# Two attentions reordered and the 4-bit feed-forward rebuilt, in a kernel of two transformer blocks

## The chip, the cores and the metric

One NeuronCore of a Trainium2 chip runs the whole program. The metric is device microseconds of one launch, here the median of three. The engines are TensorE (PE in the profile, with PEld its weight loads), VectorE (DVE), ScalarE (ACT), GpSimd (POOL) and SyncE (SP), which only issues transfers. Each works through its own instructions in the order written; semaphores tie them together.

## The reference, cut to what matters

Eight batches of 256 tokens, width 128, go through two blocks with modulated LayerNorms. Block 0: full attention over 16 heads of width 8, then a mixture of 16 experts with a shared expert. Block 1: an attention that picks one block of 32 keys out of eight, then a feed-forward whose activations and weights are rounded to 4 bits in blocks of 16. All arrays are float32.

```python
h = layernorm(x) * (1 + ca) + sa;  x = x + ga * attention0(h)          # softmax(q k^T / sqrt(8)) v, 16 heads
h = layernorm(x) * (1 + cb) + sb;  x = x + gb * (shared(h) + experts(h))
h = layernorm(x) * (1 + ca) + sa;  x = x + ga * block_attention(h)     # one key block of 32 per query block
h = layernorm(x) * (1 + cb) + sb;  x = x + gb * ffn4(h)                # second set of modulation rows
def q4(x):   # blocks of 16
    scale = maximum(max(abs(xb)) / 6, 1e-12)
    return round_to_grid(abs(xb / scale)) * sign(xb) * scale           # grid 0 .5 1 1.5 2 3 4 6
ffn4(h) = q4(silu(q4(h) @ q4(wg).T) * (q4(h) @ q4(wu).T)) @ q4(wd).T   # width 352
```

## The kernel before, in words

The tokens lie as 16 tiles of 128 rows, two to a batch. Every engine has its order of work written out by hand in Python loops; waits are on counting semaphores.

**First attention** (`pe_attention`, `act_attention`, `dve_attention`). A batch has four groups of four head pairs. For each pair TensorE computes the scores twice: "natural" ones (`nat_half`, L749), from which VectorE takes row maxima (L944) one batch ahead, and transposed ones (`t_half`, L758), which ScalarE turns into exponentials (`act_exp`, L1019) in a ring of twelve `prob` buffers. Four head pairs lie on the four groups of 32 rows of the array. `pe_scores_1` and `pe_scores_2` interleave t halves and natural halves; `pe_values` (L845) multiplies the exponentials by the values. Three banks hold t scores, three natural ones. In the last batch no natural scores are left and the same order issues the t halves alone. The last four `prob` buffers are the staging tiles `qk_c`, from which SyncE copies the heads to their padded places (`sp_heads`, L408, eight copies for each of four chunks); `act_exp` therefore waits at fill 8 for chunk 2's copies and at fill 10 for chunk 3's. `sp_rows` (L415) brings each batch's maxima to the padded queries.

**Between** lie the shared expert, router and experts, then the gates' rows of the second block (`pe_mod_kind`, L259, `act_mod_kind`, L268), the transposes of the 4-bit weights, and the second block's first LayerNorm (L326).

**Second attention** (`pe_blocks`, `act_blocks`, `dve_blocks`, `pool_blocks`). Step s of a software pipeline does scores of batch s (L1533), block maxima and subtraction (L1660, L1664), exponentials (L1618), transposes of them for s-1 (L1542), values of tiles 2s+2 and 2s+3 (L1519, masked by VectorE at L1652), the weighted product (L1555), normalisation (L1672, L1676), and for s-2 the output's transpose and projection (L1564, L1573), then the gate (L1683) and the addition on GpSimd (L1716). Keys of two batches (L1508, spread by four ScalarE copies, L1613) and values share one bank, `B_KV`.

**Feed-forward** (`pe_ffn`, `act_ffn`, `dve_ffn`, `pool_ffn`), eight pairs of tiles. It begins when all statistics of the third LayerNorm are there: fold on VectorE, root on GpSimd for all 16 tiles at once (L301). Each pair is normalised by ScalarE (L1937), transposed (`x_T`, L1864), modulated (L1945), transposed back into PSUM (`h_back`, L1872). VectorE takes block maxima (L2027), scales (L2042), reciprocals (L2045) and products (L2048); ScalarE makes a "magic" number from them (L1952, L1954) and VectorE (L2061) and GpSimd (L2075, L2080) subtract it twice and scale. TensorE transposes (L1881) and multiplies by gate and up (L1890); silu (L1966), the gated product (L2033), and the same rounding for 704 columns (L2038, L2053, L1972, L1974, L2067, L2085, L2090), transposes (L1901), the down product (L1910) and the addition (L2013). Step s of VectorE holds the rounding of h for pair s and of the activations for pair s-2. Transfers out are issued by SyncE for each pair added.

## Time and profile before

| what | value |
|---|---|
| runs | 495.5, 496.91, 494.38 us; median 495.5 |
| profiled execution | 494.56 us; its span, first to last instruction, 492.8 us |
| granted TensorE clock, mean | 0.888 |
| busy share | PE 79%, PEld 50%, DVE 60%, ACT 46%, POOL 33% |
| chain that ended last | PE 59%, DVE 17%, ACT 9%, issue 6%, DMA 4%, POOL 2% |
| costliest group | L944 DVE maxima, 128 of 687 ns, 82.9 us |
| next | L749 PE 84.0 us, L758 PE 79.5 us, L1019 ACT 70.0 us |

The stages, from the timeline: first attention to about 182 us, shared expert and router to 246, experts and their return to 303, LayerNorm and block choice to 325, second attention to 401, feed-forward to the end. Shares of busy time are means over stages with different limits; what a change is worth is read from the stage it is in.

### The profile page before, as it was taken

To read this page: it belongs to the slowest core of one execution; us is meant where nothing else is said; L and a number is where in the kernel's file an instruction comes from. 1 tells how busy PE (TensorE), PEld (TensorE's weight loads), DVE (VectorE), ACT (ScalarE), POOL (GpSimd) and SP (SyncE) were. 2 spreads that over 40 slices of the span, in tenths; PEclk is the share of its full clock that TensorE was granted. 3 is DMA by queue.
4 is the path that set the end of the run, shared out by engine and by line. 5 is a ranking of instruction groups with operands and counts; after the bars stand their busy time and mean duration, and the time that the engine had idled before them with its cause. 6 is when DMAs were issued, how large, how long until landed. Compare 5 with 4: busy or idle time off the path is not lost.

```text
span 492.8 us, 10895 instructions
## 1 busy us (share of the span) xinstructions
PE 391.7 (79%) x4184; PEld 245.3 (50%) x4184; DVE 296.4 (60%) x680; ACT 224.3 (46%) x455; POOL 162.9 (33%) x227
## 2 busy tenths in 40 slices
PE   3787979999999997999899972474999626657775
PEld 2453635555555554765556662133666523345545
DVE  6554637777778325368745557444677632778751
ACT  4412536666666653441133352323554415576541
POOL 4720000153245436027347772200011132354622
PEclk9977679999999999699999998559899955999975
DMA  5423201120221293001223102000000000000000
GB/s 155 58 29 49 38 9 53 50 53 3 73 72 51 55 325 100 0 12 48 70 80 91 48 2 85 0 1 1 5 4 4 3 2 0 0 11 12 21 23 21
DMA packets 21689, 21.14 MB, mean 43 GB/s; under 512 B 2983, under 2 KB 16043, under 8 KB 21640
## 3 DMA queue, kind: packets, MB, share of 16 engines
q1 hardware_dynamic: 20136, 18.35, 14.8%
q0 software_dynamic: 1504, 2.12, 1.3%
q8 instruction: 34, 0.56, 0.5%
q14 instruction: 15, 0.12, 0.1%
HBM read 12.80 MB, written 6.27 MB: 39 GB/s over the span
## 4 chain that ended last, share of the span: by engine, by line
PE 59%; DVE 17%; ACT 9%; issue 6%; DMA 4%; POOL 2%; SPq 2%; DVEq 0%; ACTq 0%; POOLq 0%
PE ps L758 10%; PE ps L845 7%; PE ps L749 7%; PE ps L1354 4%; PE ps L1217 3%; DMA arena<-arena 2%; PE ps L1519 2%; PE ps L1890 2%; SPq L408 2%; PE ps L1369 2%; PE ps L1228 2%; PE ps L1910 2%; DVE arena L1269 2%; PE ps L1533 1%; PE ps L1502 1%
## 5 line engine op out<-in xcount | busy, mean ns | idle before, releaser
L944 DVE TENSOR_REDUCE arena<-ps 128x2 f32<-128x512 f32 x128 | 82.9, 687 | 45.0 <-PE ps L749 44.4
L1019 ACT ACTIVATE arena<-ps 128x512 f32<-128x512 f32 x128 | 70.0, 594 | 48.5 <-PE ps L758 44.7
L749 PE MATMUL ps<-arena 32*128 32x256 f32 x512 | 84.0, 434 | 3.7 <-DMA arena<-arena 1.9
L758 PE MATMUL ps<-arena 32*128 32x256 f32 x512 | 79.5, 424 | 3.5 <-ACT arena L1019 2.6
L758 PEld LDWEIGHTS ps<-arena 32*128 32x128 f32 x512 | 48.7, 196 | 27.1 <-issue 22.6
L749 PEld LDWEIGHTS ps<-arena 32*128 32x128 f32 x512 | 53.2, 200 | 9.7 <-DVE arena L944 3.4
L845 PE MATMUL ps<-arena 128*9 128x256 f32 (+1 forms) x512 | 41.1, 395 | 0.0
L1182 POOL DMA_INDIRECT routed<-arena x31 | 32.9, 1061 | 21.6 <-DVE arena L1411 12.1
L1716 POOL TENSOR_TENSOR x<-x,arena 128x256 f32<-128x256 f32 x8 | 5.8, 725 | 82.5 <-DVE arena L1683 82.5
L1217 PE MATMUL ps<-hT,weights 128*128 128x512 f32 x64 | 32.8, 646 | 0.0
L1890 PE MATMUL ps<-wmod,arena 128*128 128x352 f32 x64 | 25.9, 557 | 4.4 <-ACT arena L1960 3.6
L493 POOL TENSOR_TENSOR x<-x,xn 128x256 f32<-128x256 f32 x8 | 5.8, 730 | 64.8 <-DMA xn<-mod_rows 64.8
L1174 POOL DMA_INDIRECT slots<-arena x16 | 16.7, 1045 | 26.6 <-DVE arena L1161 22.0
L1910 PE MATMUL ps<-weights,arena 128*128 128x128 f32 (+1 forms) x96 | 15.8, 325 | 10.6 <-ACT arena L1983 10.6
L1354 PE MATMUL ps<-weights,arena 128*128 x62 | 21.4, 427 | 2.7 <-issue 1.0
L1519 PE MATMUL ps<-wattn,h 128*32 128x128 f32 x512 | 17.3, 275 | 6.7 <-ACT arena L1613 3.6
L496 POOL TENSOR_TENSOR x<-x,arena 128x256 f32<-128x256 f32 x8 | 5.8, 728 | 49.7 <-DVE arena L970 49.7
L1228 PEld LDWEIGHTS ps<-weights,arena 128*128 128x128 f32 x128 | 16.3, 196 | 11.8 <-DVE arena L1269 10.1
L1228 PE MATMUL ps<-weights,arena 128*128 128x128 f32 x128 | 18.0, 287 | 5.1 <-DVE arena L1269 5.1
L1255 ACT ACTIVATE arena<-ps 128x512 f32<-128x512 f32 x16 | 9.4, 596 | 27.7 <-PE ps L1217 27.7
L1407 DVE TENSOR_TENSOR arena<-arena,ps 128x128 f32<-128x128 f32 x31 | 8.9, 288 | 19.9 <-ACT arena L1383 19.9
L1389 ACT ACTIVATE arena<-ps 128x128 f32<-128x128 f32 x31 | 8.6, 277 | 26.3 <-PE ps L1362 26.3
(283 smaller groups left out, 803.3 us busy)
## 6 DMA issues: line engine op xcount, KB each, us to landing
arena<-arena SPq DMA_DIRECT2D x34, 64.0 KB
slots<-zeros SPq DMA_DIRECT2D x8, 258.0 KB, 8.9
arena<-slots SPq DMA_DIRECT2D x16, 129.0 KB, 2.2
bc<-mod_rows SPq DMA_DIRECT2D x8, 256.0 KB, 3.1
weights<-in_wgu SPq DMA_DIRECT2D x8, 256.0 KB, 3.8
x<-in_x SPq DMA_DIRECT2D x4, 256.0 KB, 4.8
...
```

What stands on the lines that cost most here:

```text
L749: return pe.matmul(NAT_BANK[(4 * group + j) % 3][:, qt * SEQ:(qt + 1) * SEQ], qp[32 * r_:32 * r_ + 32, b // 2, g, at + qt * P:at + (qt + 1 ...
L758: return pe.matmul(T_BANK[(4 * group + r_) % 3][:, kt * SEQ:(kt + 1) * SEQ], kp[32 * r_:32 * r_ + 32, b // 2, g, at + kt * P:at + (kt + 1) ...
L845: mm = pe.matmul(ps_pv[32 * r_:32 * r_ + wide, hf * SEQ:(hf + 1) * SEQ], v[:, TPB * b + kt, 4 * hf + r_, :], prob[(4 * group + r_) % 12][: ...
L944: dve.tensor_reduce(by_head[:, :, NAT_ROWS[j], g2], NAT_BANK[fill % 3].rearrange("p (t k) -> p t k", t=TPB), AX_X, ALU.max).then_inc(s["na ...
L1019: act.activation(prob[fill % 12], T_BANK[fill % 3], ACT.Exp, scale=SCALE).then_inc(s["exp"], 1)
L1182: pool.indirect_dma_start(y_dram, bass.IndirectOffsetOnAxis(ap=slot_token[:, t, :], axis=0), ex_y[:, t, :], None, bounds_check=TOK - 1, oo ...
L1217: mm = pe.matmul(ps_t[f % 2][:, a * 512:(a + 1) * 512], w_sh[:, a, f * P:(f + 1) * P], hT[:, 512 * c:512 * (c + 1)], start=True, stop=True)
L1228: mm = pe.matmul(ps_pv[:, k * P:(k + 1) * P], shT[f][:, k * P:(k + 1) * P], w_shd[:, f, :], start=f == 0 and k == 0, stop=f == FT - 1, ski ...
L1354: pe.matmul(G_BANK[p], slot_T[p], w_gu[:, ds(numbers[t], 1), :].rearrange("p n f -> p (n f)"), start=True, stop=True).then_inc(m["gu_mm"], 1)
L1519: mm = pe.matmul(B_KV[32 * a:32 * a + 32, i * P:(i + 1) * P], h_sel[:, at:at + BLK], wattn[1][:, 2, :], start=True, stop=True)
L1890: mm = pe.matmul(FGU[:, n, a, 0:W1], xT[t % 2][:, n * P:(n + 1) * P], wuT[:, a * W1:(a + 1) * W1], start=True, stop=True)
L1910: mm = pe.matmul(F_Y[:, n, :], aT[t % 2][0:w, n, c, :], wdT[0:w, t, c, :], start=c == 0, stop=c == 2)
```

## The change

1. *First attention.* The ring of `prob` buffers has ten entries instead of twelve, so `act_exp` no longer waits for chunk 3's copies; it waits for the value products of the group that last read the buffer. In the last batch a group's eight t halves are issued together, alternating over the four row groups, and the t scores use six banks (`t_bank`).
2. *Modulation rows.* `pe_mod_kind` and `act_mod_kind` also run for kinds SB and CB, between the experts and the weights' transposes.
3. *Second attention.* Values are made per batch: 32 x 4 products of 32 columns, only the columns of the heads that the partition group keeps, and one masking product on VectorE (with `vmask4`; `vmask` and its copy are gone). On TensorE `project` moves from s-2 to s-3 and ahead of `prob_T`; on VectorE `softmax` comes before `gate`, and `normalise` before `next_stats`.
4. *Third LayerNorm.* VectorE folds each batch's statistics with `bn_aggr` inside the second attention. For batches 0 to 4 GpSimd takes root and offset, ScalarE normalises (step s-5), GpSimd multiplies and adds the modulation rows. For batches 5 to 7 the root is taken together at the end, and VectorE normalises and modulates after its step 1 (`dve_ln3_tail`).
5. *Feed-forward.* `normal`, `modulate`, `x_T` and `h_back` are gone: h is read from SBUF (`h_pair`). `q_T` has two banks. The scaling (L2042 before) is a `scalar_tensor_tensor` against a broadcast constant `f_floor`. `h_sum` moves from VectorE to GpSimd. `a_sum` is done one step later, last but for the addition; `a_out` on GpSimd, and `a_T` and `down` on TensorE (s-5), follow.

```diff
-prob = [r.take(512) for _ in range(8)] + [qk_c[side][c] for c in range(2) for side in range(2)]
+prob = [r.take(512) for _ in range(8)] + [qk_c[side][0] for side in range(2)]
...
+LAST = 16 * (NB - 1)
+LAST_BANK = [T_BANK[1], NAT_BANK[2], NAT_BANK[0], T_BANK[2], T_BANK[0], NAT_BANK[1]]
+
+def t_bank(fill):
+    return T_BANK[fill % 3] if fill < LAST else LAST_BANK[(fill - LAST) % 6]
+
...
+    if fill in (LAST + 1, LAST + 2, LAST + 5):
+        pe.wait_ge(s["nat_read"], {1: 16 * NB - 2, 2: 16 * NB - 1, 5: 16 * NB}[fill - LAST])
+    elif fill >= LAST + 6:
+        pe.wait_ge(s["exp"], fill - 5)
+    elif fill >= LAST:
+        pe.wait_ge(s["exp"], {0: LAST - 2, 3: LAST - 1, 4: LAST}[fill - LAST])
+    elif fill >= 3:
         pe.wait_ge(s["exp"], fill - 2)
...
-    if group:
+    if 0 < group <= 4 * (NB - 1):
         t_half(pe, group - 1, 3, 1)
-        if nat - 1 < 4 * NB:
-            nat_half(pe, nat - 1, 3, 1)
-    if group == 4 * NB:
+        nat_half(pe, nat - 1, 3, 1)
+    if not more:
+        for half_ in range(2):
+            for r_ in range(4):
+                t_half(pe, group, r_, half_)
         return
     t_half(pe, group, 0, 0)
...
+    if nat >= 4 * NB:
+        return
...
         act.wait_ge(s["loaded"][2], 16 * 8)
-    if fill == 10:
-        act.wait_ge(s["loaded"][3], 16 * 8)
     act.wait_ge(s["t_mm"], fill + 1)
-    if group >= 3:
-        act.wait_ge(s["pv"], group - 2)
-    act.activation(prob[fill % 12], T_BANK[fill % 3], ACT.Exp, scale=SCALE).then_inc(s["exp"], 1)
+    if fill >= 10:
+        act.wait_ge(s["pv"], (fill - 10) // 4 + 1)
+    act.activation(prob[fill % 10], t_bank(fill), ACT.Exp, scale=SCALE).then_inc(s["exp"], 1)
 
...
+    def values(b):
+        if b % 2 == 0:
+            pe.wait_ge(m["k_exp"], 4 * (b // 2) + 4)
         else:
-            pe.wait_ge(m["v_exp"], t)
-        for i in range(BPT):
-            at = t * P + i * BLK
+            pe.wait_ge(m["v_exp"], b)
...
+        for i in range(NBLK):
+            at = b * SEQ + i * BLK
...
             for a in range(4):
-                mm = pe.matmul(B_KV[32 * a:32 * a + 32, i * P:(i + 1) * P], h_sel[:, at:at + BLK],
-                               wattn[1][:, 2, :], start=True, stop=True)
+                mm = pe.matmul(B_KV[32 * a:32 * a + 32, i * 32:(i + 1) * 32], h_sel[:, at:at + BLK],
+                               wv_by[:, :, a, :], start=True, stop=True)
         mm.then_inc(m["v_mm"], 1)
+
+    wv_by = wattn[1][:, 2, :].rearrange("p (r h d) -> p r h d", r=4, h=4)
...
-        pe.wait_ge(m["v_exp"], 2 * b + 2)
+        pe.wait_ge(m["v_exp"], b + 1)
...
-    values(1)
-    for s in range(NB + 2):
+    for s in range(NB + 3):
         if s < NB:
             scores(s)
+        if 0 <= s - 3 < NB:
+            project(s - 3)
         if 0 <= s - 1 < NB:
             prob_T(s - 1)
         if s + 1 < NB:
-            values(2 * s + 2)
+            values(s + 1)
         if 0 <= s - 2 < NB:
             out_T(s - 2)
         if 0 <= s - 1 < NB:
             weighted(s - 1)
-        if s + 1 < NB:
-            values(2 * s + 3)
-        if 0 <= s - 2 < NB:
-            project(s - 2)
...
     for s in range(NB + 2):
+        if 0 <= s - 5 < LN3_LAST:
+            act_ln3_normalise(act, s - 5)
...
+    def values(b):
+        dve.wait_ge(m["v_mm"], b + 1)
+        shape = [P, NBLK * 4, 4, DH]
+        dst = vexp[:, b * NBLK:(b + 1) * NBLK, :].rearrange("p n (r h c) -> p (n r) h c", r=4, h=4)[:, :, :, 0:DH]
+        src = B_KV[:, 0:NBLK * 32].rearrange("p (n d) -> p n d", d=DH)
+        dve.tensor_tensor(dst, src.unsqueeze(2).to_broadcast(shape),
+                          vmask4.unsqueeze(1).unsqueeze(3).to_broadcast(shape), ALU.mult).then_inc(m["v_exp"], 1)
...
+        dve_ln3_fold(dve, b)
...
     values(0)
-    values(1)
     for s in range(NB + 4):
+        if s < NB:
+            softmax(s)
         if 0 <= s - 3 < NB:
             gate(s - 3)
-        if s < NB:
-            softmax(s)
         if s + 1 < NB:
-            values(2 * s + 2)
+            values(s + 1)
+        if 0 <= s - 1 < NB:
+            normalise(s - 1)
         if 0 <= s - 4 < NB:
             next_stats(s - 4)
-        if 0 <= s - 1 < NB:
-            normalise(s - 1)
-        if s + 1 < NB:
-            values(2 * s + 3)
...
-
-ffn = sems("ffn", "loaded w_step wq wT_mm wT diag wd_mm wdT ready xhat xT_mm hT h_mm max inv h_norm h_sq h_magic "
+        if 0 <= b - 2 < LN3_LAST:
+            ln3_modulate(pool, b - 2)
+        if 0 <= b - 1 < LN3_LAST:
+            pool_ln3_root(pool, TPB * (b - 1), TPB)
...
+def dve_ln3_fold(dve, b):
+    for t in range(TPB * b, TPB * b + TPB):
+        dve.wait_ge(ln[3]["stat"], ln[3]["stat0"] + t + 1)
+        dve.bn_aggr(lnt[:, 1:7:5, t], stats[:, t, :]).then_inc(ffn["fold"], 1)
+
+def pool_ln3_root(pool, t0, tiles_):
+    f, ts = ffn, slice(t0, t0 + tiles_)
+    n = LN3_ROOT * (t0 // TPB)
+    pool.wait_ge(f["fold"], t0 + tiles_)
+    pool.tensor_scalar(lnt[:, 6, ts], lnt[:, 6, ts], EPS, None, ALU.add).then_inc(f["root"], 1)
+    pool.wait_ge(f["root"], n + 1)
+    pool.tensor_tensor(lnt[:, 7, ts], lnt[:, 6, ts], half[:, ts], op=ALU.pow).then_inc(f["root"], 1)
+
+def pool_ln3_offsets(pool, b):
+    f = ffn
+    pool.wait_ge(f["root"], LN3_ROOT * b + 2)
+    for t in range(TPB * b, TPB * b + TPB):
+        pool.tensor_scalar(lnt[:, 0, t:t + 1], lnt[:, 1, t:t + 1], lnt[:, 7, t:t + 1], -1.0,
+                           ALU.mult, ALU.mult).then_inc(f["root"], 1)
+
+def act_ln3_normalise(act, b):
+    f = ffn
+    act.wait_ge(f["root"], LN3_ROOT * (b + 1))
+    for t in range(TPB * b, TPB * b + TPB):
+        act.activation(h[:, t, :], x[:, t, :], ACT.Identity, bias=lnt[:, 0, t:t + 1], scale=lnt[:, 7, t:t + 1])\
+           .then_inc(f["xhat"], 1)
+
+def dve_ln3_normalise(dve, b):
+    dve.wait_ge(ffn["root"], LN3_ROOT * LN3_LAST + 2)
+    for t in range(TPB * b, TPB * b + TPB):
+        dve.tensor_scalar(h[:, t, :], x[:, t, :], lnt[:, 1, t:t + 1], lnt[:, 7, t:t + 1],
+                          ALU.subtract, ALU.mult).then_inc(ffn["xhat"], 1)
+
+def ln3_modulate(eng, b, nb=1):
+    f = ffn
+    hb = h[:, TPB * b:TPB * (b + nb), :].rearrange("p (b t) e -> p b t e", t=TPB)
+    spread = lambda kind: bc[:, b:b + nb, kind, :].unsqueeze(2).to_broadcast([P, nb, TPB, P])
+    eng.wait_ge(f["xhat"], TPB * (b + nb))
+    eng.tensor_tensor(hb, hb, spread(2), op=ALU.mult).then_inc(f["scaled"], nb)
+    eng.wait_ge(f["scaled"], b + nb)
+    eng.tensor_tensor(hb, hb, spread(1), op=ALU.add).then_inc(f["h"], nb)
+
+def dve_ln3_tail(dve):
+    for b in range(LN3_LAST, NB):
+        dve_ln3_normalise(dve, b)
+    ln3_modulate(dve, LN3_LAST, NB - LN3_LAST)
...
-    x_T(0)
-    h_back(0)
-    for s in range(NPAIR + 4):
-        if s + 1 < NPAIR:
-            x_T(s + 1)
-        if 0 <= s - 1 < NPAIR:
+    for s in range(1, NPAIR + 5):
+        if s - 1 < NPAIR:
             q_T(s - 1)
+        if 0 <= s - 5 < NPAIR:
+            a_T(s - 5)
+        if s - 1 < NPAIR:
             gate_up(s - 1)
-        if s + 1 < NPAIR:
-            h_back(s + 1)
-        if 0 <= s - 3 < NPAIR:
-            a_T(s - 3)
-            down(s - 3)
+        if 0 <= s - 5 < NPAIR:
+            down(s - 5)
...
-    act.wait_ge(f["ready"], 2)
-    normal(0)
-    normal(1)
-    modulate(0)
-    for s in range(NPAIR + 4):
-        if s + 1 < NPAIR:
-            modulate(s + 1)
-        if s + 2 < NPAIR:
-            normal(s + 2)
+    act.wait_ge(f["base"], 1)
+    for s in range(NPAIR + 5):
         if 0 <= s - 1 < NPAIR:
             q_T(s - 1)
+        if 0 <= s - 5 < NPAIR:
+            a_T(s - 5)
         if s < NPAIR:
             h_magic_(s)
+        if 0 <= s - 1 < NPAIR:
+            silu(s - 1)
         if 0 <= s - 2 < NPAIR:
             a_magic(s - 2)
-        if 0 <= s - 1 < NPAIR:
-            silu(s - 1)
-        if 0 <= s - 3 < NPAIR:
-            a_T(s - 3)
...
-    dve.wait_ge(ln[3]["root"], ln[3]["root0"] + 1)
-    dve.scalar_tensor_tensor(nmr, lnt[:, 1, :], -1.0, lnt[:, 7, :], ALU.mult, ALU.mult).then_inc(f["ready"], 1)
-    for s in range(NPAIR + 4):
...
-            dve.tensor_scalar(f_scale[q][:, cols], f_max[q][:, cols], 1.0 / 6.0, 1e-12, ALU.mult, ALU.max)\
+            least = f_floor.to_broadcast([P, cols.stop - cols.start])
+            dve.scalar_tensor_tensor(f_scale[q][:, cols], f_max[q][:, cols], 1.0 / 6.0, least, ALU.mult, ALU.max)\
                .then_inc(f["inv"], 1)
...
             if with_h:
-                dve.scalar_tensor_tensor(blocks_of(h_norm[h % 3]), blocks_of(F_H), SHRINK, widen(f_inv[q][:, HB]),
-                                         ALU.mult, ALU.mult).then_inc(f["h_norm"], 1)
+                if h_ >= 3:
+                    dve.wait_ge(f["hq"], h_ - 2)
+                dve.scalar_tensor_tensor(blocks_of(h_norm[h_ % 3]), blocks_of(h_pair(h_)), SHRINK,
+                                         widen(f_inv[q][:, HB]), ALU.mult, ALU.mult).then_inc(f["h_norm"], 1)
...
             if with_a:
-                if a >= 2:
-                    dve.wait_ge(f["a_sum"], a - 1)
                 dve.scalar_tensor_tensor(blocks_of(f_norm[a % 2]), blocks_of(f_act[a % 2]), SHRINK,
                                          widen(f_inv[q][:, AB]), ALU.mult, ALU.mult).then_inc(f["a_norm"], 1)
-        if 0 <= s - 4 < NPAIR:
-            add(s - 4)
-        if with_h:
-            dve.wait_ge(f["h_magic"], h + 1)
-            if h >= 3:
-                dve.wait_ge(f["hq"], h - 2)
-            dve.tensor_tensor(h_sum[h % 3], h_magic[h % 2], h_norm[h % 3], ALU.subtract)\
-               .then_inc(f["h_sum"], 1)
-        if with_a:
-            dve.wait_ge(f["a_magic"], a + 1)
-            if a >= 2:
-                dve.wait_ge(f["aq"], a - 1)
-            dve.tensor_tensor(f_sum[a % 2], f_magic[a % 2], f_norm[a % 2], ALU.subtract)\
-               .then_inc(f["a_sum"], 1)
+        if 0 <= s - 3 < NPAIR:
+            a_sum(s - 3)
+        if s == 1:
+            dve_ln3_tail(dve)
+        if 0 <= s - 5 < NPAIR:
+            add(s - 5)
 
...
     def h_out(t):
+        pool.wait_ge(f["h_magic"], t + 1)
+        pool.wait_ge(f["h_norm"], t + 1)
+        pool.tensor_tensor(h_sum[t % 3], h_magic[t % 2], h_norm[t % 3], op=ALU.subtract).then_inc(f["h_sum"], 1)
         pool.wait_ge(f["h_sum"], t + 1)
         pool.tensor_tensor(h_sum[t % 3], h_magic[t % 2], h_sum[t % 3], op=ALU.subtract)\
...
-    pool.memset(f_base, BASE).then_inc(f["ready"], 1)
-    for s in range(NPAIR + 2):
+    pool.memset(f_base, BASE).then_inc(f["base"], 1)
+    pool.memset(f_floor, 1e-12).then_inc(f["base"], 1)
+    for s in range(NPAIR + 3):
         if s < NPAIR:
             h_out(s)
-        if s >= 2:
-            a_out(s - 2)
+        if s >= 3:
+            a_out(s - 3)
```

## Rows read from the trace of the kernel before

**Rows 1.** Busy time of each engine by stretch; columns as the first line names them.
```profile
core 0: us, PE busy (x) PEld busy (x) DVE busy (x) ACT busy (x) POOL busy (x), PEclk, DMA share, GB/s
66.00:68.00 2.00, 2.00 (x16) 0.62 (x16) 0.00 (x0) 0.53 (x2) 0.00 (x0) 0.50 0.02 4
...
442.72:450.52 7.80, 5.74 (x32) 4.15 (x32) 6.50 (x11) 5.54 (x11) 4.20 (x5) 1.00 0.07 18
352.82:366.32 13.50, 12.61 (x415) 9.30 (x416) 9.98 (x15) 7.02 (x10) 1.23 (x2) 1.00 0.02 4
```
**Rows 2.** Timeline of ScalarE after 61 us: start, us, instruction, idle before and releaser.
```profile
64.73 0.60 ACT L1019 ACTIVATE arena<-ps 128x512 f32<-128x512 f32 x1 [3.77 <-DMA arena<-arena]
```
**Rows 3.** Timeline of TensorE after that stall.
```profile
66.53 1.04 PE L845 MATMUL ps<-arena 128*9 128x256 f32 x8
...
72.02 0.63 PE L845 MATMUL ps<-arena 128*25 128x256 f32 x8
```
**Rows 4.** Timeline of the last batch of the first attention.
```profile
173.18 0.63 PE L845 MATMUL ps<-arena 128*25 128x256 f32 x8
...
173.74 1.13 PE L758 MATMUL ps<-arena 32*128 32x256 f32 x8
174.47 1.09 ACT L1019 ACTIVATE arena<-ps 128x512 f32<-128x512 f32 x2 [0.54 <-PE ps L758]
...
174.80 0.62 PE L845 MATMUL ps<-arena 128*9 128x256 f32 x8
```
**Rows 5.** Timeline around the modulation rows and the LayerNorm transposes.
```profile
288.33 2.05 PE L259 MATMUL ps<-ident,modc 128*128 128x128 f32 x16 [0.38 <-DVE arena L1411]
...
313.46 1.32 PE L326 MATMUL ps<-ident,xn 128*128 128x128 f32 x4 [13.96 <-DVE xn L312]
```
**Rows 6.** Timeline of the second attention: value and weighted products, block maxima.
```profile
349.86 0.77 PE L1555 MATMUL ps<-arena 128*32 128x36 f32 x64
...
350.70 1.08 PE L1519 MATMUL ps<-wattn,h 128*32 128x128 f32 x32
...
352.82 1.23 DVE L1660 TENSOR_REDUCE arena<-ps 128x32 f32<-128x1024 f32 x1 [0.28 <-PE ps L1533]
...
366.32 1.22 DVE L1660 TENSOR_REDUCE arena<-ps 128x32 f32<-128x1024 f32 x1 [0.57 <-PE ps L1533]
```
**Rows 7.** Groups of instructions by line and form, two stretches: busy, mean ns, idle before.
```profile
L1652 DVE TENSOR_TENSOR arena<-ps,arena 128x512 f32<-128x512 f32 x16 | 11.0, 688 | 9.3 <-PE ps L1519 8.6
L273 DVE BATCH_NORM_STATS2 stats<-x 128x6 f32<-128x128 f32 x16 | 3.8, 280 | 0.4 <-POOL x L1716 0.4
...
L1937 ACT ACTIVATE arena<-x,arena,lnt 128x128 f32<-128x128 f32 x16 | 6.9, 484 | 7.5 <-DVE arena L2016 7.5
```
**Rows 8.** Timeline of the feed-forward: the small scaling alone, and beside GpSimd.
```profile
421.98 0.20 DVE L2042 TENSOR_SCALAR arena<-arena 128x60 f32<-128x60 f32 x1
...
428.54 1.39 POOL L2090 TENSOR_TENSOR arena<-arena 128x704 f32<-128x704 f32 x1
428.94 1.03 DVE L2042 TENSOR_SCALAR arena<-arena 128x60 f32<-128x60 f32 x1
```
**Rows 9.** Timeline and, last line, the durations (min/median/max) of the subtraction L2067.
```profile
425.49 0.62 POOL L2080 TENSOR_TENSOR arena<-arena 128x256 f32<-128x256 f32 x1
...
425.82 1.03 DVE L2067 TENSOR_TENSOR arena<-arena 128x704 f32<-128x704 bf16 x1 [1.17 <-ACT arena L1974]
...
L2067 DVE TENSOR_TENSOR arena<-arena x8: 894/1034/1045, 425.8 to 480.2; 128x704 f32<-128x704 bf16 x8
```
**Rows 10.** Timeline of the feed-forward: root, first block maximum, first and last gate product.
```profile
402.28 2.92 POOL L301 TENSOR_TENSOR lnt<-lnt,half 128x16 f32<-128x16 f32 x1 [1.78 <-DVE lnt L296]
...
408.51 0.42 DVE L2027 TENSOR_REDUCE arena<-ps 128x16 f32<-128x256 f32 x1 [3.11 <-PE ps L1872]
...
420.13 0.89 DVE L2033 TENSOR_TENSOR arena<-arena,ps 128x704 f32<-128x704 f32 x1
...
474.99 0.89 DVE L2033 TENSOR_TENSOR arena<-arena,ps 128x704 f32<-128x704 f32 x1 [1.94 <-ACT arena L1966]
```

128 lines of the change are left out of this document (45 added, 83 removed).

## The prediction

> **What bounds the kernel now.** I read busy times by stretch first [rows 1]. In the first attention (to 182 us) TensorE is the queue that everything follows. In the second, over the two batches from 352.82 to 366.32 us, it is busy 12.61 of 13.50 us, VectorE 9.98, ScalarE 7.02 [rows 1]: TensorE is nearly full, and in the gaps it waits for the shared key/value bank. The feed-forward is different. From one product of gate and up to the next there are 7.80 us, in which VectorE is busy 6.50, TensorE 5.74, ScalarE 5.54, GpSimd 4.20 [rows 1]. Part of VectorE's 6.50 is no work: see part 5.
>
> Then I read the timeline at four places: the stall of the first attention at 61 us [rows 2, 3], its last batch [rows 4], the second attention [rows 6], the feed-forward [rows 8 to 10]; rows 7 give single durations.
>
> **1. The wait for chunk 3 in `act_exp`.** Exponential 10 waits for the eight copies of chunk 3 because its buffer is one that they read. ScalarE stands still 3.77 us until 64.73 [rows 2]. With a ring of ten buffers it waits only for chunk 2 and for group 0's value products, which come before it on TensorE. TensorE ran one phase of 1.06 us on [rows 4] and then stood behind this exponential, 2.7 us. There is a second cost: the granted clock of the stretch 66 to 68 us is 0.50, the lower level (1.2 GHz), after that stall, and the value products take 1.04 us instead of 0.63 [rows 1, 3]. From 66.53 to 72.02 two half groups pass in 5.49 us [rows 3]; at full clock one takes 1.62 us [rows 4], so 2.25 us more are lost, and I estimate another 0.6 in the half group before. If the stall goes, so does the slow stretch: 5.6 us. What is late next is the row transfer for batch 1. It is now issued about 4 us sooner, while the chunk 3 copies are still in flight, and can land at 65 to 66 us where TensorE wants it at 64.9. I take off 0.4. Bounds: 2.7 (the clock falls anyway) and 6.1. Taken: **5.2**. The ring of ten costs nothing later: exponential 4g+2 now waits for the value products of group g-2, which TensorE's order puts ahead of the scores it reads.
>
> **2. Last batch of the first attention.** Now every half group issues four score halves, two of them on the same 32 rows of the array, in 1.13 us, though the natural scores that used to run beside them are gone; values follow in 0.63, pitch 1.62 [rows 4]. In the rewritten loop all eight halves of a group go at once, over four row groups and six banks. In earlier batches eight halves (four of each kind) need the time that four need here, so I price eight at the 1.06 us between 173.74 and 174.80 [rows 4] and save one such phase in each of four groups: 4.2 us. ScalarE's sixteen exponentials then stand closer: 1.09 us a pair [rows 4], 2.2 a group, beside 2.2 on TensorE; o_out and oT_out fall in between. I take off 0.6 for that. Taken **3.6**, between 1.5 (ScalarE takes the rest) and 4.2. The stage behind it starts from TensorE's queue and shifts as a whole.
>
> **3. Extra rows of the modulation, two kinds.** Each is 16 more matmul records on TensorE as in the present row, 2.05 us, and two copies on ScalarE: 4.1 us more before the weights' transposes. TensorE is idle 13.96 us before the LayerNorm transposes at 313.46 [rows 5], which hides it. Cost 0; 4.1 if that idle time were gone.
>
> **4. Second attention.** Per batch the values took two tile groups of 1.08 us on TensorE [rows 6] and two VectorE products of 0.688 [rows 7]. Now there are 64 records of 32 columns, nearly the shape of L1555, whose 64 take 0.77 us, and one product of 1024 elements, as L1660's 1.23 us [rows 6]. Over two batches TensorE: 12.61 - 4 x 1.08 + 2 x 0.77 = 9.8. VectorE: 9.98 - 4 x 0.69 + 2 x 1.23 + 4 aggregations = 10.4 (an aggregation is not in the trace: between 0 and the 0.28 of a statistics instruction [rows 7]; I take 0.2, as it reads six numbers). ScalarE gets four normalisations of 0.48 [rows 7]: 8.9. So VectorE is the next bound, at 5.2 us a batch. Not all of it is reached: the keys of the next chunk wait for both products of the chunk before, and at s = 5 ScalarE must normalise batch 0 before it makes the keys, some 2 us. I take 5.9 against today's 6.75 ((366.32 - 352.82)/2 [rows 6]): seven steps x 0.85 = 6.0. The first scores need one value group ahead of them instead of two: 2.0. The tail, with project one step later, -0.5. Taken **7.5**, bounds 2 and 11. GpSimd, busy 1.23 us in two batches today [rows 1], gets two operations of the size of its addition and five small ones a batch, some 3 us; they hide beside VectorE's 5.2.
>
> **5. The feed-forward.** *Start.* Today the root (402.28, 2.92 us), a normalisation, two transposes and a modulation stand before the first block maximum at 408.51; the first gate product comes at 420.13, 11.6 us later, behind a gate/up at the lower clock [rows 10]. Now batches 0 to 4 are ready when the stage begins, and the root covers 6 of 16 columns: between 1.1 (6/16) and 2.9 us, taken 1.4. VectorE starts at about 403.1, 5.4 earlier. From there the chain is today's, plus 0.6 because h_sum is slower on GpSimd and three steps share it: **4.8** us earlier at the gate product. VectorE's tail for batches 5 to 7 lies in the wait for that gate/up.
>
> *Steps.* VectorE's small scaling of 60 columns takes 0.20 us alone (421.98), but 1.03 when GpSimd works: it ends at 429.97, where GpSimd's multiplication ends at 429.93 [rows 8]. In the new form it has two tensor inputs instead. The wait of 1.16 us for the magic number goes (the sum comes a step later), and h_sum moves to GpSimd. VectorE's own work is then 6.50 - 0.83 - 0.42 = 5.3, GpSimd's 4.20 + 0.67 = 4.87, TensorE's under 5.74. But VectorE's two-input subtraction L2067, started at 425.82, also ends late: 1.03 us, its fastest 0.894; GpSimd had been busy until 426.11 [rows 9], and 426.11 plus 704 elements at one a cycle gives its end. So two inputs in SBUF wait for GpSimd too. The new step has four such instructions: scale, h product (h came from PSUM before), a product, a sum: 2.4 us together. If they and GpSimd's 4.87 exclude each other, the step is no less than 6.7 to 7.3. The nearest row is that of L2067, so I take 7.1. Laid out in order, the seven intervals between gate products are 4.9, 5.9, 6.1 (GpSimd still half loaded) and four of 7.1: 45.3 us against 474.99 - 420.13 = 54.9 [rows 10]. Saved **9.6**.
>
> The Trainium skill (SBUF — State Buffer, Who interferes with whom) says that a Vector instruction with two SBUF inputs contends with a GpSimd instruction that reads SBUF, and that the later one waits for the whole of the other. This speaks against swapping the scaling for a two-input form. By this rule the step would be the 7.1 above; read as holding for plain subtractions only, it would be 6.0. The trace agrees for L2067 (1.03 against 0.894) and shows no two-input scalar_tensor_tensor beside GpSimd.
>
> *Tail.* From the last gate product to the end of the span are 492.8 - 474.99 = 17.8 us [rows 10]. Now the sum of pair 6 comes behind the last product, so GpSimd's work for pairs 6 and 7 stands in a row, and TensorE's transposes and down products for 5, 6, 7 follow one after another through one bank: 1 us longer at full clock, 4.3 at the lower one. Cost **2.7**.
>
> **Sum.** 5.2 + 3.6 + 7.5 + 4.8 + 9.6 - 2.7 = 28.0. The profiled execution took 494.56 us (span 492.8, 1.8 around it): 466.6. The median of 495.5 is 0.9 above that execution, so the median forecast is **467.5**. A measurement of this kernel can tell about 0.5%, 2.5 us, from no change.
>
> **Rivals.**
> - *The lock spares scalar_tensor_tensor.* For it: L2067 is a plain subtraction, the only kind seen. Then only the a sum waits, and TensorE (5.74 less two transposes of 0.4, plus hand-overs) sets about 6.0: 4 x 1.1 less, 463; with a TensorE that keeps its full clock in the tail, 459. Chance 0.20.
> - *The second attention keeps its pace.* ScalarE normalises before it makes keys and copies, so TensorE waits for it instead of for the bank; GpSimd's chain add, modulate, root, offsets feeds that. For it: of 13.5 us a pair of batches ScalarE has 4.6 left after the 1.9 added, and the order is fixed. A step of 6.75 again: 6 us lost and 1 to 2 in the start: 475. Chance 0.20.
> - *The first stall moves instead of going.* The row transfer queues behind the chunk copies until they are all in; TensorE stops for it and the clock falls as before. 472.7. For it: eight 64 KB transfers are in flight; against: only 8 KB are wanted. Chance 0.08.
> - *Slower: the feed-forward goes one engine at a time.* Each product feeds GpSimd through ScalarE, and each GpSimd operation holds off the next VectorE one. Wholly serial, a step is 5.3 + 4.87 and some nine hand-overs of 0.1: 11.0, eight steps x 3.9 = 31 us more, 498.7. It decides from a step of 10.6 us. Against it: today products read from PSUM run beside GpSimd unharmed. Chance 0.03.
>
> **How the numbers follow.** My forecast's case has 0.47 with 462 to 473; the rivals 0.20, 0.20, 0.08, 0.03; 0.02 for several gains failing together so that it ends level. Leaving out the ends gives 457 to 481. Faster by over 0.5%: 0.95; within: 0.02; slower: 0.03.
>
> **What would show it.** ScalarE's 3.77 us before exponential 10 is gone, and the clock of 66 to 68 us is 1.00; rows of the first attention after it stand 5 us earlier. The last batch takes 11 to 12 us instead of 15. L1660's spacing falls from 6.75 to about 5.9. In the feed-forward the scaling of 60 columns is short when GpSimd is idle and stretched when it works; if it is always 0.2, the second case holds. The h and a products, today constant, show two lengths. A step under 6.2 or over 8 would prove the lock reading wrong; a spacing of L1660 of 6.5 or more, the second attention's.

## The result, and the profile of the changed kernel

The changed kernel takes 480.5 us (median of 4 runs, 476.1 to 482.5) beside 495.05 of the kernel before in the same session: ratio 0.9688, 95% interval 0.9608 to 0.9768. The forecast was 467.5, the range 457 to 481: the direction is right, but the gain is 15 us where I had 28, and the range holds by half a microsecond only: two of the four runs, 482.1 and 482.5 us, lie outside it. Runs of one kernel spread here by 2 to 11 us with the mean granted clock (norm_last below: 465.1 us at 0.910, 475.9 at 0.874); ratios use only runs within 1.5% of their kernel's fastest, medians use all, and the profiled executions of blocks_values, norm_last and nl_old_values are longer than that. So each part is read from its own stretch of a profiled execution.

The profiled execution took 482.11 us (span 480.3) against 494.56 (492.8): 12.5 less. The spans fall apart as follows; the ends of each stretch are first and last starts of groups of instructions of one line. Of the changed kernel (durations in ns, then first and last start):

```profile
L1023 ACT ACTIVATE arena<-ps x128: 570/597/616, 53.1 to 173.4; 128x512 f32<-128x512 f32 x128
L1663 DVE TENSOR_REDUCE arena<-ps x8: 1211/1225/1225, 329.1 to 379.5; 128x32 f32<-128x1024 f32 x8
L1717 POOL TENSOR_TENSOR x<-x,arena x8: 722/728/744, 351.7 to 396.4; 128x256 f32<-128x256 f32 x8
L2052 DVE TENSOR_TENSOR arena<-arena,ps x8: 877/883/890, 410.4 to 455.2; 128x704 f32<-128x704 f32 x8
```

And of the kernel before, the same four (exponentials, score maxima, additions to x, gate products):

```profile
L1019 ACT ACTIVATE arena<-ps x128: 569/597/597, 50.6 to 180.3; 128x512 f32<-128x512 f32 x128
L1660 DVE TENSOR_REDUCE arena<-ps x8: 1224/1224/1225, 339.2 to 386.8; 128x32 f32<-128x1024 f32 x8
L1716 POOL TENSOR_TENSOR x<-x,arena x8: 721/724/732, 358.3 to 399.8; 128x256 f32<-128x256 f32 x8
L2033 DVE TENSOR_TENSOR arena<-arena,ps x8: 872/874/890, 420.1 to 475.0; 128x704 f32<-128x704 f32 x8
```

| stretch | before | after | change | predicted |
|---|---|---|---|---|
| to the first exponential | 50.6 | 53.1 | +2.5 | 0 |
| first attention, to its last exponential | 129.7 | 120.3 | -9.4 | -8.8 |
| to the first score maximum of the second | 158.9 | 155.7 | -3.2 | -2.0 |
| its seven steps | 47.6 | 50.4 | +2.8 | -6.0 |
| last maximum to last addition to x | 13.0 | 16.9 | +3.9 | +0.5 |
| to the first gate product | 20.3 | 14.0 | -6.3 | -4.8 |
| seven intervals between gate products | 54.9 | 44.8 | -10.1 | -9.6 |
| last gate product to the end | 17.8 | 25.1 | +7.3 | +2.7 |
| sum | | | -12.5 | -28.0 |

Two rows carry the miss: the second attention with its tail (+6.7 where I had -5.5) and the last tail. The +2.5 at the front goes with the clock of that execution. These are windows of the changed kernel (columns as in [rows 1]; second line: the slow place of before; third: one interval of the feed-forward):

```profile
28.00:36.00 8.00, 7.22 (x33) 5.31 (x34) 2.93 (x6) 1.02 (x2) 0.19 (x2) 0.50 0.12 15
66.00:68.00 2.00, 2.00 (x34) 1.25 (x30) 1.40 (x3) 1.09 (x2) 0.00 (x0) 1.00 0.01 1
442.30:448.60 6.30, 4.88 (x28) 3.78 (x28) 5.91 (x10) 4.08 (x8) 4.71 (x6) 1.00 0.07 21
```

The granted clock of 28 to 36 us is 0.50, the lower level (1.2 GHz); in the kernel before it was 0.71. In first_ring, norm_last and scale_alone below it is 0.71 and the first exponential starts at 50.6 again; in nl_shift, whose code is the same up to there, it is 0.50 and the exponential starts at 52.9. What set the clock is not shown. At 66 to 68 us the clock is now 1.00, and ScalarE's 3.77 us of standing [rows 2] are gone. An interval of the feed-forward is 6.30 us with VectorE busy 5.91, where it was 7.80 and 6.50.

The second attention of the changed kernel: timeline of step 5, and what TensorE waited for from 327 to 380 us (us in total, times, longest); below them all "issue" rows of the kernel before from 337 to 387 us:

```profile
360.29 1.13 PE L1510 MATMUL ps<-h,arena 128*128 128x512 f32 x2 [0.28 <-DVE arena L1656]
362.84 0.50 POOL L1751 TENSOR_SCALAR lnt<-lnt 128x1 f32<-128x1 f32 x2
363.37 0.88 ACT L1758 ACTIVATE h<-x,lnt 128x128 f32<-128x128 f32 x2 [3.23 <-POOL lnt L1751]
364.15 2.40 ACT L1613 ACTIVATE arena<-ps,arena 128x512 f32<-128x512 f32 x4
366.61 0.76 PE L1521 MATMUL ps<-wattn,h 128*32 128x32 f32 x64 [2.67 <-ACT arena L1613]
```
```profile
PE ps L1521 <- ACT arena L1613: 5.3, 2, 2.7
PE ps L1537 <- issue: 3.3, 3, 1.5
PE ps L1510 <- DVE arena L1656: 3.0, 2, 2.8
PE ps L1559 <- issue: 1.9, 1, 1.9
PE ps L1568 <- ACT arena L1624: 1.8, 4, 0.5
PE ps L1521 <- issue: 1.0, 1, 1.0
```
```profile
PE ps L1533 <- issue: 0.5, 1, 0.5
PE ps L1555 <- issue: 0.2, 1, 0.2
```

The keys of chunk 3 (L1510) are ready at 361.4. ScalarE, in program order, first waits for GpSimd's offsets of the third LayerNorm, normalises, and expands the keys at 364.15; TensorE stands 2.67 us for them. Unforeseen is "issue", 6.2 us in all: TensorE stops, four times of five in the middle of 64 equal products, and nothing that the profile records releases it. Before, that was 0.7 us.

### The profile page after: what moved, and what is told of

The parts are those of the page before. It is cut to its first block, busy times and chain, and to the rows that moved or that the text cites. A ratio compares the mean times of both kernels' runs of the same rounds, so it can differ in the third digit from the quotient of the medians.

```text
span 480.3 us, 10911 instructions
## 1 busy us (share of the span) xinstructions
PE 380.1 (79%) x4184; PEld 241.0 (50%) x4184; DVE 294.5 (61%) x680; ACT 220.0 (46%) x445; POOL 182.8 (38%) x266
## 4 chain that ended last, share of the span: by engine, by line
PE 62%; DVE 14%; ACT 7%; issue 7%; POOL 5%; DMA 3%; SPq 1%; DVEq 0%; ACTq 0%; POOLq 0%
PE ps L763 9%; PE ps L748 8%; PE ps L852 7%; PE ps L1358 4%; PE ps L1931 4%; PE ps L1951 2%; PE ps L1221 2%; PE ps L1373 2%; PE ps L1537 2%; DVE arena L1273 2%; PE ps L1232 2%; PE ps L1504 1%; DMA arena<-arena 1%; PE ps L1559 1%; ACT arena L1624 1%
## 5 line engine op out<-in xcount | busy, mean ns | idle before, releaser
L748 PE MATMUL ps<-arena 32*128 32x256 f32 x512 | 84.2, 439 | 2.8 <-DVE arena L950 1.6
L763 PE MATMUL ps<-arena 32*128 32x256 f32 x512 | 72.5, 415 | 0.9 <-ACT arena L740 0.9
L748 PEld LDWEIGHTS ps<-arena 32*128 32x128 f32 x512 | 53.5, 201 | 9.4 <-DVE arena L950 3.8
L763 PEld LDWEIGHTS ps<-arena 32*128 32x128 f32 x512 | 45.1, 192 | 21.5 <-issue 19.5
L852 PE MATMUL ps<-arena 128*9 128x256 f32 (+1 forms) x512 | 40.1, 387 | 0.7 <-ACT arena L1032 0.7
L1221 PE MATMUL ps<-hT,weights 128*128 128x512 f32 x64 | 31.5, 624 | 0.0
L1178 POOL DMA_INDIRECT slots<-arena x16 | 16.7, 1041 | 24.8 <-DVE arena L1165 20.3
L1358 PE MATMUL ps<-weights,arena 128*128 x62 | 22.8, 452 | 2.6 <-issue 1.0
L1931 PEld LDWEIGHTS ps<-wmod,arena 128*128 128x128 f32 x64 | 13.4, 219 | 13.8 <-ACT arena L1982 7.0
```

Of the source, the lines that this page charges most:

```text
L748: return pe.matmul(NAT_BANK[(4 * group + j) % 3][:, qt * SEQ:(qt + 1) * SEQ], qp[32 * r_:32 * r_ + 32, b // 2, g, at + qt * P:at + (qt + 1 ...
L763: return pe.matmul(t_bank(4 * group + r_)[:, kt * SEQ:(kt + 1) * SEQ], kp[32 * r_:32 * r_ + 32, b // 2, g, at + kt * P:at + (kt + 1) * P], ...
L852: mm = pe.matmul(ps_pv[32 * r_:32 * r_ + wide, hf * SEQ:(hf + 1) * SEQ], v[:, TPB * b + kt, 4 * hf + r_, :], prob[(4 * group + r_) % 10][: ...
L1178: pool.indirect_dma_start(slot_dram, bass.IndirectOffsetOnAxis(ap=pos_i[:, t:t + 1], axis=0), h_scaled[:, t, :], None).then_inc(m["scatter ...
L1221: mm = pe.matmul(ps_t[f % 2][:, a * 512:(a + 1) * 512], w_sh[:, a, f * P:(f + 1) * P], hT[:, 512 * c:512 * (c + 1)], start=True, stop=True)
L1358: pe.matmul(G_BANK[p], slot_T[p], w_gu[:, ds(numbers[t], 1), :].rearrange("p n f -> p (n f)"), start=True, stop=True).then_inc(m["gu_mm"], 1)
```

## The experiments

Medians over all runs; "before" is the kernel before on the same chip.

**first_ring**: `prob[... % 12]` with chunk 3's buffers becomes `prob[... % 10]` without them, and the wait for chunk 3 goes, on the kernel before.

> The kernel before, with part 1 of the change alone (ring of ten probability buffers, no wait for chunk 3). My sum says 5.2 us less than before, ratio 0.9895: the 3.77 us before exponential 10 go, and the slow-clock stretch at 66 to 68 us with them. Rival (the stall goes but the clock falls in that place anyway): 2.7 us less, ratio 0.9945, with a granted clock near 0.50 somewhere between 60 and 75 us.

487.6 us against 494.5, ratio 0.9868 (0.9778 to 0.9957). The trace is sharper: first to last exponential 123.8 us instead of 129.7, 5.9 less, and the granted clock is 1.00 from 60 to 75 us. My sum's case; the time alone would not exclude the rival's 0.9945.

**first_both**: the last batch over six banks, in addition (`t_half` of all four rows, both halves, in one go; the waits of the new banks).

> The kernel before, with both edits of the first attention (ring of ten, last batch over six banks). My sum says 8.8 us less, ratio 0.982; the changed kernel's trace, from first exponential to the stage behind, shows 9.4. Rival (part of the changed kernel's earlier end of the first attention comes from elsewhere in the change, or from the clock of that one execution): 6 us or less, ratio above 0.988.

485.5 us, ratio 0.982 (0.9746 to 0.9895), as my two terms had it. From first to last exponential 120.3 us, exactly that of the changed kernel: another 3.5.

**blocks_values**: the kernel before with the rebuilt values alone (order of TensorE's step, in short):

```
-  values(2s+2) ... out_T, weighted, values(2s+3), project(s-2)
+  values(s+1)  ... out_T, weighted, project(s-2)
```

> The kernel before, with only the rebuilt values of the second attention (64 products of 32 columns and one VectorE product a batch, one step of values instead of two). Theory A (the rebuild is sound, and the changed kernel lost its gain to ScalarE's normalisation): the spacing of the score maximum falls from 6.8 to about 6.0 us and the kernel is 6 to 8 us faster, ratio 0.984 to 0.988. Theory B (TensorE runs out of instructions once its products are short): TensorE stops for 1 to 2 us in the middle of groups of products with nothing to wait for, as at 343.97 and 354.14 us of the changed kernel, which it does not do in the kernel before, the spacing stays above 6.5 us, and the gain is 2 to 3 us, ratio 0.994 to 0.996.

490.9 us against 494.5, ratio 0.9915 (0.9873 to 0.9958). TensorE's longest waits from 337 to 387 us, and in the last line the busy times:

```profile
PE ps L1572 <- ACT arena L1625: 3.9, 3, 1.5
PE ps L1505 <- DVE arena L1649: 2.8, 1, 2.8
PE ps L1563 <- ACT arena L1619: 1.7, 4, 0.5
PE ps L1572 <- DVE arena L1672: 1.1, 1, 1.1
PE ps L1516 <- issue: 1.0, 1, 1.0
PE ps L1554 <- issue: 1.0, 1, 1.0
337.00:387.00 50.00, 36.17 (x1492) 25.84 (x1479) 34.47 (x46) 23.05 (x31) 3.63 (x5) 0.93 0.02 4
```

Theory B's time and spacing: seven steps 47.6 us, to the tenth what they were, though TensorE is busy 36.2 of 50 us where it was 44.0. But B's cause is only part of it (2 us of stops inside groups). The removed products had been covering a wait: the projection (L1572) needs ScalarE's copy L1625, which stands behind the 1.06 us exponential of the step, and the second tile group of values used to run meanwhile. The kernel before shows no wait there in the same stretch; now 3.9 us.

**norm_last**: the changed kernel; in ScalarE's step only (in short):

```
-  act_ln3_normalise(s-5); keys; prob_T; exp; out_T
+  keys; prob_T; exp; out_T; act_ln3_normalise(s-5)
```

> The changed kernel, with ScalarE's third-LayerNorm normalisation moved from the head of its step in the second attention to the end. Theory A (order on ScalarE): the keys' expansion at 364.15 us starts 2.8 us earlier, the copy of the last transposes 1.4 us, and with the clock that then stays up 4 to 6 us are gained on the changed kernel, 475 us or ratio 0.960 to the kernel before. Theory B (supply of instructions sets the pace): under 1.5 us, ratio 0.966 or above.

470.6 us against 494.5, ratio 0.9418 (0.9328 to 0.9508). The keys of chunk 3 now go at once (timeline; last line: all score maxima):

```profile
357.01 1.13 PE L1510 MATMUL ps<-h,arena 128*128 128x512 f32 x2 [0.28 <-DVE arena L1656]
358.17 2.43 ACT L1613 ACTIVATE arena<-ps,arena 128x512 f32<-128x512 f32 x4 [1.32 <-PE ps L1510]
L1663 DVE TENSOR_REDUCE arena<-ps x8: 1223/1224/1225, 325.6 to 371.7; 128x32 f32<-128x1024 f32 x8
```

The steps take 46.2 us here and 44.3 in nl_tail, the same code; with the normalisation first they took 50.4, and in the two other kernels here with that order (sum_in_step, scale_alone) 47.8 and 48.5. So the order is worth 3.7 us in the mean, theory A; the same code differs by 2 to 3 us from trace to trace, but the two groups do not overlap. The median fell by 10, more than the steps explain. Of its six runs three take 465.1 to 467.0 us at a mean clock of 0.901 to 0.911, three 474.2 to 476.0 at 0.874 to 0.892; what makes the difference is not shown.

**nl_shift**: norm_last with 32 small products in an idle place ahead of the loop (shortened).

```
+  for _ in range(32): pe.matmul(B_MISC[0:32, 0:32], h_sel[:, 0:32], wattn[1][:, 2, 0:32])
```

> As norm_last, with 32 more small products on TensorE (about 128 instructions, into a bank that nobody uses yet) while it waits for the first keys; nothing else is touched and they lie in idle time. Theory A (TensorE runs out of instructions, which arrive in blocks of 16 KB: after the block fetched at 343.2 us in the changed kernel it goes on at 345.83): the blocks end half a block earlier in the loop, so the stops in the middle of groups, at product 61 of 64 of the weighted values of batch 1 and after product 42 and 54 of the scores of batches 4 and 7, go to other places, or go away, and each still ends 2.2 to 2.7 us after a fetch of 16 KB. Theory B (the stops come from something at these places in the loop, such as a bank or a semaphore the profile does not show): they stay where they are. Time: within 3 us of norm_last either way.

First the stops of the changed kernel, then its instruction transfers from 340 to 348 us in 40 slices of 0.2 us (a block of 16 KB in slice 17, at 343.2, and one in slice 36, at 347.0, that no stop follows); below both, the stops of nl_shift.

```profile
343.23 0.74 PE L1559 MATMUL ps<-arena 128*32 128x36 f32 x61
345.83 0.26 PE L1559 MATMUL ps<-arena 128*32 128x36 f32 x3 [1.86 <-issue]
...
355.69 0.48 PE L1537 MATMUL ps<-arena,weights 32*32 32x128 f32 x22 [1.54 <-issue]
...
379.04 0.43 PE L1537 MATMUL ps<-arena,weights 32*32 32x128 f32 x10 [1.29 <-issue]
```
```profile
GB/s 0 0 0 0 0 0 0 0 0 0 0 0 0 0 0 0 82 0 0 0 0 0 0 0 0 0 0 0 0 0 0 0 0 0 0 82 0 0 0 0
```
```profile
338.39 1.00 PE L1537 MATMUL ps<-arena,weights 32*32 32x128 f32 x56 [1.33 <-issue]
...
356.81 0.87 PE L1537 MATMUL ps<-arena,weights 32*32 32x128 f32 x41 [0.69 <-issue]
...
364.66 0.87 PE L1546 MATMUL ps<-ident,arena 128*128 128x128 f32 x6 [1.16 <-issue]
```

The stops with 3, 22 and 10 products left stand at the same products in norm_last and nl_tail, and moved here to 56 and 41 left and into the transposes. Each ends 2.2 to 3.0 us after a block's transfer began (343.2 to 345.83; in nl_shift 336.0 to 338.39, 362.0 to 364.66). So they belong to places in TensorE's instruction stream, not in the loop: theory A. The distances say the same: counted in product records of the timeline, the stops of the changed kernel stand 127, 253, 379 and 253 apart, those of nl_shift 255, 507, 126, 253 and 127, and the two of the kernel before 126. These are one to four times 126 to 127.5, while a step of the loop has 206 records or more.

The steps take 42.1 us with 4.6 us of stops and a granted clock of 1.00 (norm_last 46.2 us at 0.87, nl_tail 44.3 at 0.92). The run times do not show this gain: 471.6 us against 493.2, ratio 0.9542 (0.9473 to 0.9611), where norm_last has 0.9418.

**nl_old_values**: norm_last with the old values (two tile groups, two VectorE products).

> As norm_last, with the old values of the second attention (two tiles of 128-column products and two VectorE products a batch). TensorE then has 2 x 1.08 instead of 0.76 us of value products a batch, for the same number of instructions. Theory A (supply of instructions sets the pace, so that shorter products only wait): no stop over 0.5 us in the middle of a group, and the score maximum's spacing is the same 6.6 us as in norm_last, or at most 0.4 longer. Theory B (engine time sets it, as my sum had it): spacing longer by 0.8 to 0.9 us a batch, 6 us in all.

488.6 us against 493.2. Its own runs spread from 480.8 to 489.1. The steps take 53.0 us (331.3 to 384.3), 6.8 more than in norm_last, 8.7 more than in nl_tail. The clock does not explain that: it is 0.97 over these steps, against 0.87 and 0.92. Theory A fell: the stops are still there (3, 22, 57 and 10 products left, 6.1 us in all), so they do not come from short products, and in this order the rebuild is worth about what my sum gave it. Beside the kernel before, this one has the new order with the old values, and the third LayerNorm (which nl_old_order below finds to cost nothing); it is 5.4 us slower in its steps, at nearly the same clock (0.97, was 0.96). So rebuild and order pay only together; that rests on one trace of each.

**nl_old_order**: norm_last with `project(s-2)` last in TensorE's step and VectorE's gating ahead of the softmax.

> As norm_last, with the old order of the second attention otherwise: the projection of batch s-2 last in TensorE's step s, and VectorE's gating ahead of the softmax. Theory A (the new order is what makes the short value products pay, as they gained nothing in the old one): the score maximum's spacing goes back from 6.3 to 6.6 us (norm_last, nl_tail) to 6.8, and the kernel is 1 to 4 us slower than norm_last. Theory B (the order is neutral or a cost, since the tail behind the last scores is 18 us in place of 13): the tail is 3 to 5 us shorter and the kernel up to 4 us faster than norm_last.

473.6 us against 493.1, ratio 0.9638 (0.9577 to 0.97). The steps take 47.1 us. That is on theory A's side, but only 1.0 more than in norm_last, and norm_last and nl_tail, the same code there, differ by 1.9. Plainer is the wait of the projection for ScalarE's copy, which is back:

```profile
PE ps L1577 <- ACT arena L1630: 3.9, 4, 1.0
```

The tail is 14.6 us against 18.3 in norm_last, but nl_tail with the new order has 14.9, so the order does not decide it. And with the third LayerNorm in the blocks the steps are 0.5 shorter than in blocks_values: last in ScalarE's step, it costs nothing.

**sum_in_step**: the changed kernel, with the rounding sum in its old step.

```
-  if 0 <= s - 3 < NPAIR: a_sum(s - 3)     # then the tail of the LayerNorm, then add(s - 5)
+  add(s - 4); a_sum(s - 2)                # GpSimd, a_T, down one step earlier too
```

> The changed kernel, with the rounding sum of the gate product back in its own step (after the addition), GpSimd, TensorE and the additions one step earlier. My prediction's terms: the step grows by most of the 1.16 us that VectorE then waits for the magic number (seven intervals, up to 8 us), and the tail after the last gate product shrinks by 2.7 us. Theory A (the tail's real price was 7.3): the tail shrinks to about 18 us, the intervals grow by about 7 us in all, and the two cancel: within 2 us of the changed kernel. Theory B (the step is held by GpSimd and TensorE, not by VectorE's wait): intervals stay at 6.3 to 6.6 us and the kernel gains 5 us or more.

483.3 us against 493.2, ratio 0.981 (0.9737 to 0.9883). Its gate products:

```profile
L2052 DVE TENSOR_TENSOR arena<-arena,ps x8: 877/878/889, 404.4 to 461.5; 128x704 f32<-128x704 f32 x8
```

The seven intervals take 57.2 us against 44.8; the end follows 19.0 us after the last, against 25.1. The late sum is worth 12.3 us in the steps and costs 6.1 in the tail. Theory A in direction, but the two do not cancel: 6 us remain in the trace, and by the ratios (0.981 against 0.9688) as well. Without it, all other edits of the feed-forward together make the steps longer than before (57.2, was 54.9).

**scale_alone**: the changed kernel with the small scaling as one-input `tensor_scalar`.

> The changed kernel, with VectorE's small scaling of block maxima back in its one-input form. Theory A (both forms wait for GpSimd: before, the one-input form took 0.20 us alone and 1.03 beside GpSimd; the two-input form takes 0.22 and 0.83 to 0.93 in the changed kernel): the same two lengths, the same intervals between gate products, within 1 us of the changed kernel. Theory B (the form matters): one length only, and the steps 0.3 us or more longer or shorter, 2 to 5 us in all.

476.8 us against 493.1, ratio 0.9683 (0.9629 to 0.9738); the changed kernel has 0.9688. Its scaling, and under it that of the changed kernel (shortest, median, longest):

```profile
L2061 DVE TENSOR_SCALAR arena<-arena x10: 175/195/652, 393.6 to 449.7; 128x60 f32<-128x60 f32 x6, 128x16 f32<-128x16 f32 x2, 128x44 f32<-128x44 f32 x2
```
```profile
L2062 DVE SCALAR_TENSOR_TENSOR arena<-arena x10: 176/261/925, 400.2 to 457.1; 128x60 f32<-128x60 f32 x6, 128x16 f32<-128x16 f32 x2, 128x44 f32<-128x44 f32 x2
```

Both forms wait now and then, neither as before (median 1030 ns): what shortened it is when it runs, not its form. The intervals take 43.6 us in sum, against 44.8: theory A, but for 0.2 us.

**nl_tail**: norm_last; pair 5 in banks 2 and 3, pair 6 in 4 and 5, pair 7 in the old ones, and the transposes of pair t+1 ahead of the down products of pair t.

> As norm_last, with the last three pairs of the feed-forward in banks of their own (those of gate and up, free by then), and each pair's transposes ahead of the down products of the pair before. Theory A (the tail is a chain through one bank: transposes 1.52, copies 1.0, products 2.93, addition 0.42, 6.0 us a pair at the lower clock, three times): from the last gate product to the end 18 to 20 us instead of 25.1, 5 to 7 us less than norm_last, 464 us. Theory B (the tail waits for GpSimd's rounding of pairs 6 and 7, to 465.8 us in the changed kernel): under 2 us less.

465.4 us against 493.2, ratio 0.9473 (0.941 to 0.9535). Its gate products, in a span of 462.1 us:

```profile
L2063 DVE TENSOR_TENSOR arena<-arena,ps x8: 877/883/890, 399.3 to 444.2; 128x704 f32<-128x704 f32 x8
```

From the last gate product to the end there are 17.9 us, against 25.4 in norm_last. Theory A. The run times do not show it against norm_last (0.9473 against 0.9418; the intervals overlap), but best (below) and nl_shift differ by the tail alone, and there the ratios are 0.9391 and 0.9542, 7.5 us. The chain it breaks, in the timeline of the changed kernel:

```profile
465.98 1.51 PE L1942 MATMUL ps<-ident,arena 128*128 128x128 f32 x6 [0.61 <-DVE x L2028]
467.53 0.60 ACT L2002 ACTIVATE arena<-ps 128x512 f32<-128x512 f32 x1 [5.14 <-PE ps L1942]
468.02 0.37 ACT L2005 ACTIVATE arena<-ps 96x256 f32<-96x256 f32 x1
...
471.42 0.42 DVE L2028 TENSOR_TENSOR x<-ps,x 128x256 f32<-128x256 f32 x1 [5.58 <-PE ps L1951]
471.99 1.52 PE L1942 MATMUL ps<-ident,arena 128*128 128x128 f32 x6 [0.61 <-DVE x L2028]
```

Each pair's transposes (1.5 us at the lower clock, 0.82 at the full one) wait for the addition of the pair before: 6.0 us a pair.

**best**: norm_last, nl_tail and nl_shift together.

> norm_last, nl_tail and nl_shift together: ScalarE normalises last in its step, the last three pairs of the feed-forward have banks of their own, and 32 small products shift TensorE's stream of instructions by half a block. Theory A (the three gains lie in different stretches and add): 4 us less than nl_tail's 465.4 where the shifted stream shortens the seven steps from 44.3 or 46.1 to 42.2, so 462 us, ratio 0.938. Theory B (a stop that goes in one place comes back in another, since the stream is as long as before): 465 us.

462.6 us against 493.1, ratio 0.9391 (0.9349 to 0.9433): 30.5 us off the kernel before in the same session, and by the ratios some 15 off the changed one. Theory A by the median; the profiled execution (467.9, the slowest of six) had steps of 44.2 us. nl_shift, best and best_filled have 43.4 in the mean, norm_last and nl_tail 45.2: some 2 us for the shift, with few executions behind it. The ratios leave its worth open: 4 us gained from nl_tail to best, 6 lost from norm_last to nl_shift.

**best_filled**: best with useless products where TensorE waits.

> As best, with useless products of 512 columns on TensorE where it waits: seven in the 10.5 us before the feed-forward's first transposes, two behind the transposes of pair 5. Theory A (what the idle time costs is the lower clock after it): the first gate/up products take 2.6 us instead of 4.1, the transposes of pair 6 0.8 instead of 1.54, and the kernel is 2 to 3 us faster than best. Theory B (the first product of the feed-forward waits for VectorE and GpSimd anyway, and the extra instructions cost stops): no faster than best, or up to 2 us slower.

463.1 us, ratio 0.9377 (0.9332 to 0.9422): no gain, theory B's time. It does not decide the question at the start: the seven filling products took 6.2 us at the full clock, ended at 391.6, and the first gate/up at 398.0 was again slow (4.49 us). The two in the tail kept the transposes of pair 6 at 0.88 us instead of 1.54, and the tail was 18.4 us, not shorter than best's 17.9.

## Why the prediction was right in direction and half the size

**Part 1, the wait for chunk 3** (5.2): right. 5.9 in the trace of first_ring; the slow stretch at 66 us went with the stall, and the row transfer did not take its place.

**Part 2, the last batch** (3.6): right. 3.5, by first_both.

**Part 3** (0): right. The 48 modulation records take 5.74 us and TensorE still idles 10.06 before the LayerNorm transposes, 13.96 before [rows 5].

**Part 4, the second attention** (7.5): this is the step that failed: its steps and tail together cost 6.7 us where I had 5.5 gained. In the prediction: "So VectorE is the next bound, at 5.2 us a batch ... I take 5.9 against today's 6.75". The first score maximum did come earlier, by 3.2 us (2.0 in blocks_values). The steps got 2.8 longer (1.3 in the mean of the three kernels with this code), not 6.0 shorter, and the tail 3.9 longer. VectorE is busy 34.6 of 53 us there and bounds nothing. I had added up engines where the loop is a chain of hand-overs.

Three things take the place of TensorE's removed time. (a) The removed products had covered ScalarE's copies; in the old order their removal gives nothing (blocks_values), and only the new order, which puts the projection a step later, makes it pay (nl_old_order, nl_old_values). (b) ScalarE's normalisation heads its step and waits for GpSimd while keys, copy and exponential queue behind it: 3.7 us. I had named it ("ScalarE must normalise batch 0 before it makes the keys, some 2 us") and then covered it with VectorE's bound. (c) The stops for instructions, 6.2 us where the kernel before had 0.7; no row of before showed a price, and how much of them the steps would have waited anyway is not shown. The clock is lower too (0.87 in the mean from 327 to 380 us; 0.97 in the same loop before, 1.00 in nl_shift), but the stops alone do not lower it: nl_old_values has 6.1 us of them at 0.97.

My rival "the second attention keeps its pace" (475 us) was the right case, and came short by the last tail. The tail behind the last maximum goes with its clock, in kernels of nearly the same code: 14.6 us at 0.98 (nl_old_order), 14.9 at 0.83 (nl_tail), 16.1 at 0.74 (nl_shift), 16.9 at 0.65 (changed kernel), 18.3 at 0.51 (norm_last), where the kernel before has 13.0 at 0.84. So even near the full clock it is 1.6 longer, where I had 0.5; what sets the clock there stays open.

**Part 5, start** (4.8): 6.3, right in kind. **Steps** (9.6): 10.1 in sum, the right sum from parts that are not mine. Intervals 4.8, 7.4, 6.9, 6.6, 6.3, 6.3, 6.6 for my 4.9, 5.9, 6.1 and four of 7.1. Two early ones carry a gate/up of 4.14 and 4.18 us at the lower clock instead of 2.6. The steady ones are shorter than the 7.1 of the exclusive reading, because not all four two-input instructions meet GpSimd: from 433 to 448 us the a product and the a sum keep their 0.88. Those that do meet it wait, the h product most plainly (timeline of the changed kernel):

```profile
438.11 1.37 POOL L2105 TENSOR_TENSOR arena<-arena 128x704 f32<-128x704 f32 x1
...
438.71 1.05 DVE L2070 SCALAR_TENSOR_TENSOR arena<-h,arena 128x256 f32<-128x256 f32 x1
```

It takes 0.42 us alone; here GpSimd holds on until 439.48, and it ends 0.28 later. The Trainium skill's rule (SBUF — State Buffer, Who interferes with whom) that a Vector instruction with two SBUF inputs contends with a GpSimd one that reads SBUF agrees with this, and the rival in which the lock spares this form falls. The sum a step later is the large term (12.3 us by sum_in_step); I had given it 1.16 a step.

**Tail** (2.7): 7.3. The prediction had "1 us longer at full clock, 4.3 at the lower one" and took the middle. TensorE waits longer, its clock falls sooner, and three pairs instead of two go through the 6.0 us chain. nl_tail gives all of it back (17.9 us, was 17.8).

That the median still fell inside the range, by 0.5 us, is in part luck. The steps and tail of part 4 missed by 12.2 us, the last tail by 4.6, and the front added 2.5; the other parts happened to give 3.8 more than forecast.
